# A vision tower kernel: each image's slot laid out as eight bursts and eight gaps, side work dealt over all gaps, projections by halves, maxima rows by four heads, a lead of eight

## The chip, the cores and the metric

The kernel runs on all eight cores of one Trainium2 chip. Each core works on four of the 32 images by itself; nothing is exchanged between cores. The metric is the device time in microseconds of the slowest core. Engines are named as the profile names them: PE (TensorE, the matrix engine; PEld is its weight load), DVE (VectorE), ACT (ScalarE), POOL (GpSimd) and SP (SyncE, which here issues DMAs).

## The reference, cut to what matters

For each 256x256 image: a three-level Haar transform; gates for its bands from small dot products with softmax or sigmoid; the inverse transform; then one attention block and one feed-forward block, each with a residual.

```python
h = tok(x)                     # Haar forward, gates, Haar inverse: 256 tokens of 256
# attention, 16 heads of 16, on layernorm(h); the values are the keys
k = ln(h) @ Wk ; q = ln(h) @ Wq ; v = ln(h) @ Wk
h = h + softmax(q k^T * 256**-0.5) v @ Wo + bo
# feed-forward on layernorm(h): ternary weight, activation clipped
xn = layernorm2(layernorm(h)) * gamma + beta
w_q = clip(round(weight / (mean|weight| + eps)), -1, 1)
g = max|xn|
h = h + (clip(xn * 128 / g) @ w_q) * (g * mean|weight| / 128)
```

All of it is float32. The softmax is computed with its row maximum subtracted.

## The kernel before, in words

All engines run queues of instructions written out by hand, each in its own order; semaphores tie them together. A core's four images are two groups (0 and 1) for the Haar part and four slots for the attention part.

**Ramp** (`ramp()` on each engine, about the first 46 us): loads, Haar and gates of group 0, layer norm of images 0 and 1, their transposes, the key and query projections of image 0 and image 1, and the first `LEAD` = 12 row maxima of image 0. The gate products of group 1 (`gate_product(1, n)`) run on DVE between them.

**Slots.** `slot(t)` runs four times, with 16 heads `h` in each. For each head there are two score computations of 128x512. One, a *piece* (`piece`, L913, into `ps_m`), is queries by keys without a shift, and DVE reduces it to the negated row maximum (`negm`, L725). The other, a *score* (`score`, L934, into `ps_s`), has keys as rows, and its product already holds the maximum, since the maxima rows were copied into the query tensor `qx`; ACT takes its exponential into `prob` (L505). Pieces run ahead of scores by `LEAD` heads. `burst(s, h)` (L949) issues two scores and two pieces, four 32-row tiles side by side on the array; `piece_free` lets a piece start only when the maxima of the two before it are reduced, and a score when the exponentials of the two before are done. So a slot has eight bursts, at even `h`, and what PE does between two bursts is the *gap*. Where pieces run out (the last slot), a burst is four scores.

**How maxima get into qx**: PE transposes the `negm` of eight heads (`maxima_rows`, L897), ACT copies the rows to `mT` (`max_row`), and SP moves them by two DMAs into `qx` (`max_rows`, L294); the first score of those eight heads waits for them.

**Side work of a slot**: `values` (L968, probabilities by values, four heads at a time, into `ps_o`), `keys_by_token` (transposes that make the values), `tokens` (transposes of the attention output), `transposes` of the normalised attention output (`att`), `by_token` (output projection), transposes of `z` for the feed-forward, and for images 2 and 3 their transposes and the projections `project` (keys and queries, two halves of 128 columns each, done together, evacuated 512 wide). DVE holds `plain` (keys out of PSUM), `normalise`, `residual`, the variances, the ternary weight (`ternary`). ACT holds all other copies out of PSUM and both masked copies of keys (`kx`) and queries (`qx`). Steps stand at a fixed `h`, given by if-clauses and by tables in `Slot.__init__`; several are bunched: image 2's transposes and both its projections stand behind burst 7 of slot 0 and burst 0 of slot 1.

**Group 1's inverse Haar transform** hangs on a chain through four engines: DVE `gate_logits(1)`, ACT `gate_exp(1)`, DVE `gate_values(1)`, then ACT scales the bands level by level (`gate_scale`), POOL does the inverse transform of each level, and SP moves the result into `h1` for images 2 and 3 (`token_block_in`). `variance1(2)` on DVE waits for it; it stands at `h` = 12 of slot 0.

**Tail**: the last image's attention output, two feed-forward products, a maximum over everything, and the output.

## Time and profile before

| | us |
|---|---|
| median of 3 runs | 173.91 (173.77 to 174.03) |
| the profiled execution's own time | 174.27 |
| its span on the slowest core (core 6) | 172.2 |
| spans of the eight cores | 169.7 to 172.2 |
| DVE busy | 102.8 |
| PE busy | 123.3 |
| ACT busy | 71.6 |

The span runs from the first to the last instruction on core 6; 2.1 us of the execution's time lie outside it. PE's busy time is made of pipelined matmuls, some of which ran at half clock, so it is no measure of free room. The time is read by stages: ramp, four slots, tail.

### The profile page before, as it was taken

To read this page: it belongs to the slowest core of one execution; us is meant where nothing else is said; L and a number is where in the kernel's file an instruction comes from. 1 tells how busy PE (TensorE), PEld (TensorE's weight loads), DVE (VectorE), ACT (ScalarE), POOL (GpSimd) and SP (SyncE) were. 2 spreads that over 40 slices of the span, in tenths; PEclk is the share of its full clock that TensorE was granted. 3 is DMA by queue.
4 is the path that set the end of the run, shared out by engine and by line. 5 is a ranking of instruction groups with operands and counts; after the bars stand their busy time and mean duration, and the time that the engine had idled before them with its cause. 6 is when DMAs were issued, how large, how long until landed. Compare 5 with 4: busy or idle time off the path is not lost.

```text
span 172.2 us, 3016 instructions; the slowest of 8 cores (169.7 to 172.2 us)
## 1 busy us (share of the span) xinstructions
PE 123.3 (72%) x1088; PEld 83.5 (49%) x1088; DVE 102.8 (60%) x284; ACT 71.6 (42%) x154; POOL 27.5 (16%) x44
## 2 busy tenths in 40 slices
PE   0001997799946786589969669678789687999890
PEld 0001785566634444246546445345545445577770
DVE  1687997788863424741727625566756453248891
ACT  2000400533747435341865263746364574633250
POOL 5000004000025950250200000001050025001100
PEclk9999999999975569956999999999999999999999
DMA  4997031000000050000000000000000000000015
GB/s 142 221 283 294 3 78 44 0 0 4 2 0 0 6 121 3 2 0 4 2 0 5 0 0 5 1 0 6 0 0 6 0 2 6 0 0 4 0 48 198
DMA packets 4046, 6.40 MB, mean 37 GB/s; under 512 B 512, under 2 KB 2624, under 8 KB 3904
## 3 DMA queue, kind: packets, MB, share of 16 engines
q1 hardware_dynamic: 3488, 5.95, 12.0%
q10 hardware_dynamic: 544, 0.26, 0.7%
q8 instruction: 9, 0.15, 0.4%
q14 instruction: 5, 0.04, 0.1%
HBM read 4.05 MB, written 1.05 MB: 30 GB/s over the span
## 4 chain that ended last, share of the span: by engine, by line
PE 48%; DVE 24%; DMA 9%; ACT 8%; issue 6%; SPq 1%; POOL 1%; DVEq 0%; ACTq 0%
PE ps_s L937 20%; DVE negm L725 13%; DMA gw<-gate_w 6%; PE ps_o L979 5%; PE ps_a L878 5%; DVE prob L573 3%; PE ps_a L870 2%; DMA h<-img 2%; PE ps_m L916 2%; PE ps_m L1092 2%; ACT prob L505 2%; PE ps_b L885 2%; ACT qx L405 2%; ACT kx L430 1%; PE ps_a L893 1%
## 5 line engine op out<-in xcount | busy, mean ns | idle before, releaser
L725 DVE TENSOR_REDUCE negm<-ps_m 128x2 f32<-128x512 f32 x58 | 38.0, 687 | 43.1 <-PE ps_m L916 41.4
L505 ACT ACTIVATE prob<-ps_s 128x512 f32<-128x512 f32 x58 | 32.6, 597 | 45.7 <-PE ps_s L937 40.7
L937 PE MATMUL ps_s<-qx,kx 32*128 32x256 f32 x232 | 36.2, 430 | 21.1 <-DVE negm L725 14.5
L937 PEld LDWEIGHTS ps_s<-qx,kx 32*128 32x128 f32 x232 | 23.5, 203 | 30.8 <-ACT prob L505 16.4
L916 PE MATMUL ps_m<-kp,qx 32*128 32x256 f32 x232 | 36.2, 433 | 1.1 <-ACT qx L405 0.8
L916 PEld LDWEIGHTS ps_m<-kp,qx 32*128 32x128 f32 x232 | 21.9, 203 | 1.9 <-issue 1.9
L979 PE MATMUL ps_o<-prob,vaug 128*32 128x256 f32 x256 | 18.4, 408 | 0.0
L1001 PE MATMUL ps_s<-w_attn,ident 128*128 128x256 f32 x40 | 11.6, 452 | 2.5 <-DVE gate L603 2.3
L878 PE MATMUL ps_a<-xnT,w_attn 128*128 128x256 f32 x32 | 9.9, 457 | 2.7 <-ACT attT L405 1.4
L997 PE MATMUL ps_o<-gpart,blk 128*128 128x10 f32 x4 | 0.9, 289 | 14.6 <-DVE gpart L573 14.6
L1001 PEld LDWEIGHTS ps_s<-w_attn,ident 128*128 128x128 f32 x40 | 9.0, 232 | 4.5 <-issue 2.4
L979 PEld LDWEIGHTS ps_o<-prob,vaug 128*32 128x32 f32 x256 | 6.9, 113 | 8.2 <-issue 5.6
L363 POOL TENSOR_SCALAR rs<-mv 128x2 f32<-128x2 f32 x4 | 0.8, 193 | 55.2 <-DVE mv L757 55.2
L878 PEld LDWEIGHTS ps_a<-xnT,w_attn 128*128 128x128 f32 x32 | 6.8, 225 | 5.4 <-issue 1.8
L573 DVE CUSTOM_DVE_ANT_0 prob<-coef,gw 128x48 f32<-128x48 f32 (+3 forms) x20 | 8.4, 470 | 0.5 <-DMA gw<-gate_w 0.4
L878 PE MATMUL ps_b<-xnT,w_attn 128*128 128x256 f32 x32 | 8.0, 389 | 0.0
L997 PEld LDWEIGHTS ps_o<-gpart,blk 128*128 128x128 f32 x4 | 0.9, 250 | 14.7 <-issue 14.6
L405 ACT ACTIVATE qx<-ps_b,parity 128x512 f32<-128x512 f32 (+1 forms) x10 | 5.5, 600 | 5.6 <-PE ps_b L878 5.6
L405 ACT ACTIVATE oT<-ps_o 128x256 f32<-128x256 f32 x16 | 6.3, 391 | 3.1 <-PE ps_o L979 3.1
L405 ACT ACTIVATE xnT<-ps_a 128x512 f32<-128x512 f32 x3 | 1.8, 604 | 12.7 <-PE ps_a L870 12.7
L430 ACT ACTIVATE kx<-ps_a,parity 128x512 f32<-128x512 f32 (+1 forms) x10 | 6.4, 692 | 0.9 <-DVE kp L628 0.8
L878 PEld LDWEIGHTS ps_b<-xnT,w_attn 128*128 128x128 f32 x32 | 5.8, 190 | 1.7 <-issue 1.0
(156 smaller groups left out, 203.1 us busy)
## 6 DMA issues: line engine op xcount, KB each, us to landing
gw<-gate_w SPq DMA_DIRECT2D x1, 1152.0 KB, 10.1
img<-x SPq DMA_DIRECT2D x2, 512.0 KB, 8.3
out<-prob SPq DMA_DIRECT2D x4, 256.0 KB, 2.1
h<-img SPq DMA_DIRECT2D x6, 128.0 KB, 2.8
w_attn<-attn_w SPq DMA_DIRECT2D x1, 512.0 KB, 12.4
w_ffn<-ffn_w SPq DMA_DIRECT2D x1, 512.0 KB, 12.4
w_rows<-rows SPq DMA_DIRECT2D x1, 384.0 KB, 13.6
gw<-gate_w SPq DMA_DIRECT2D x1, 368.0 KB, 6.6
```

The source lines that it names most:

```text
L405: return act.activation(to, from_, ACT.Copy, scale=scale)
L430: last = act.activation(kx[:, i, here, odd], ps[:, 0:size * T].rearrange("p (f t) -> p f t", f=size), ACT.Identity, bias=parity[:, 1 - odd ...
L505: act.activation(flat(prob[:, h % 8]), score_bank(H * i + h)[:], ACT.Exp, scale=SCALE).then_inc(exp_ok, 1)
L573: done = dve.tensor_tensor_reduce(out=junk[:, start:start + size], in0=data, in1=gw[:, start:start + size], scale=1.0, scalar=0.0, op0=ALU ...
L725: dve.tensor_reduce(negm[:, i % 2, half, :, n % HC], scores, AX.X, ALU.max, negate=True).then_inc(max_ok, 1)
L870: last = pe.transpose(ps[:, e * T + c * P:e * T + (c + 1) * P], tile[:, c, e * P:(e + 1) * P], ident[:])
L878: last = pe.matmul(ps[:, here], w_attn[:, 1 - side, e, f * P:(f + 1) * P], xnT[:, i % 2, e], start=(e == 0), stop=(e == EC - 1))
L885: last = pe.matmul(ps[:, c * E:(c + 1) * E], tileT[:, e, c * P:(c + 1) * P], w[:, e], start=(e == 0), stop=(e == EC - 1))
L916: done = pe.matmul(piece_bank(g)[:, c * T:(c + 1) * T], qx[rows, i, half, odd, c * P:(c + 1) * P], kp[rows, i, half], start=True, stop=True)
L937: done = pe.matmul(score_bank(n)[:, c * T:(c + 1) * T], kx[rows, i, half, odd, c * P:(c + 1) * P], qx[rows, i, half, odd], start=True, sto ...
L979: last = pe.matmul(ps_o[j * 2 * D:(j + 1) * 2 * D, 0:T], vaug[:, i, c, HC * (quad // 2) + 2 * j + quad % 2], prob[:, (4 * quad + j) % 8, c ...
L1001: pe.matmul(ps[:, 0:E], ident[:], w_attn[:, 0, 0], start=True, stop=True)
```

## The change

What is different, beyond names:

- `LEAD` is 8, not 12: 8 pieces stand in the ramp and 28 bursts carry pieces, where 12 and 26 did. The last 8 heads, not 12, run in bursts of four scores.
- Image 1's projections, `keys_by_token(0)` and `gate_sums(1)` leave the ramp; small dummy matmuls (`wake`) stand there and in slot 0 (`WARM_SLOT`).
- Every slot has the same table. Behind burst 0: `values` of the last quad, `keys_by_token` of this image, transposes for the next. Behind 1: half a key projection, `tokens`, maxima rows. Behind 2: `values`, half a query projection. Behind 3: `tokens`, half a key projection, maxima rows. Behind 4: `values`, transposes of `att`. Behind 5: half of the output projection, transposes of `z`, maxima rows. Behind 6: `values`, the other half. Behind 7: half a query projection, maxima rows.
- Projections are evacuated 256 wide, and `kx` is made from `kp` in SBUF, not from PSUM.
- Maxima rows go by four heads: 16 transposing steps and 16 DMAs of 4 rows, where there were 8 steps with two DMAs each.
- On DVE all side work stands behind the second reduction of a burst. `ternary` is cut in three. `variance1(2)` moves from `h` = 12 to `h` = 11, `variance1(3)` from 14 to 13. On ACT the three band scalings move from `h` = 1, 2, 3 to 5, 7, 9.
- SP's order: image 2's two token blocks, then maxima rows of image 1, then image 3's blocks.
- In the last slot and the tail: transposes of `z` of image 1 and `variance2` of image 2 move from the tail into the slot.

The core of the diff (removed lines of the slot functions stand in the kernel above):

```diff
-LEAD = 12
+LEAD = 8
+FOURS = H * (NI - 1) + 8
+WARM_SLOT = {0: 1, 8: 1, 10: 2, 12: 1}
...
-def tokens_in(g):
+def tokens_in(g, i):
     sp.wait_ge(rec_ok, g + 1)
-    for i in range(GI):
-        for b in range(CB if g else 1):
-            token_block_in(sp, g, i, b)
+    for b in range(CB if g else 1):
+        token_block_in(sp, g, i, b)
 
 def slot(t):
-    max_rows(sp, t.img(0), 1)
+    max_rows(sp, t.img(0), 2)
+    max_rows(sp, t.img(0), 3)
     if t.s == 0:
-        tokens_in(1)
+        tokens_in(1, 0)
     if t.has(1):
         max_rows(sp, t.img(1), 0)
-
-tokens_in(0)
+    if t.s == 0:
+        tokens_in(1, 1)
+    if t.has(1):
+        max_rows(sp, t.img(1), 1)
...
-def keys(i, f, ps):
+def keys(i, f):
     act.wait_ge(kp_ok, halves_done(i, f))
     for odd in range(2):
-        last = act.activation(kx[:, i, here, odd], ps[:, 0:size * T].rearrange("p (f t) -> p f t", f=size),
-                              ACT.Identity, bias=parity[:, 1 - odd:2 - odd], scale=parity[:, odd:odd + 1])
+        last = act.activation(kx[:, i, f, odd], kp[:, i, f], ACT.Identity, bias=parity[:, 1 - odd:2 - odd],
+                              scale=parity[:, odd:odd + 1])
     last.then_inc(kx_ok, 1)
...
-    keys(0, 0, ps_a)
     queries(0, 1, ps_b)
-    keys(0, 1, ps_a)
+    keys(0, 0)
     max_row(0, 0, ps_s[1])
-    keys(1, 0, ps_a)
-    queries(1, 0, ps_b)
-    evac_values(0)
+    keys(0, 1)
+    max_row(0, 1, ps_s[1])
...
+        if h == 1:
+            if t.has(-1):
+                evac_oT(i - 1, 3)
+            if t.has(1) and t.has(-1):
+                evac_xnT(i + 1, ps_c)
+            evac_values(i)
+        if h == 3:
+            if t.s == 0:
+                gate_exp(1)
+            max_row(i, 2, ps_c)
         if h == 5:
+            evac_oT(i, 0)
+            if t.has(1):
+                queries(i + 1, 0, ps_c)
+            if t.s == 0:
+                gate_scale(1, 2)
+        if h == 7:
+            max_row(i, 3, ps_c)
+            if t.s == 0:
+                gate_scale(1, 1)
+            if t.has(1):
+                keys(i + 1, 0)
+        if h == 7 and not t.has(1):
+            evac_attT(i - 1)
+        if h == 9:
+            if t.has(1):
+                evac_oT(i, 1)
+            if t.s == 0:
+                gate_scale(1, 0)
+            if t.has(1) and t.has(-1):
+                evac_attT(i - 1)
+        if h == 11:
+            if not t.has(1):
+                evac_oT(i, 1)
+            if t.has(-2):
+                evac_zT(i - 2, ps_b if t.has(1) else ps_a)
+            if t.has(1):
+                max_row(i + 1, 0, ps_c)
         if h == 13 and t.has(1):
+            evac_oT(i, 2)
+            keys(i + 1, 1)
+        if h == 15:
+            if t.has(1):
+                queries(i + 1, 1, ps_b)
+                max_row(i + 1, 1, ps_c)
+            else:
+                evac_oT(i, 2)
+
...
+    gate_product(1, 1)
     for g in range(4):
         piece(g)
-    gate_product(1, 1)
     plain(0, 1, ps_a)
-    for g in range(4, 8):
+    for g in range(4, LEAD):
         piece(g)
-    plain(1, 0, ps_a)
     gate_product(1, 2, last=True)
-    for g in range(8, LEAD):
-        piece(g)
-    gate_logits(1)
...
+        if H * i + h + LEAD < H * NI:
+            piece(H * i + h + LEAD)
+        if h == 1:
+            if t.s == 0:
+                gate_logits(1)
+            if t.has(-2):
+                normalised2(i - 2)
+        if h == 3:
+            if t.has(1):
+                plain(i + 1, 0, ps_b)
+            if t.s == 0:
+                gate_values(1)
+            if t.has(-1):
+                normalise(i - 1, 0, ps_a)
+        if h == 5:
+            if t.s == 0:
+                weight_size()
+            if t.s == 1:
+                ternary()
+            if not t.has(1):
+                normalise(i - 1, 1, ps_b)
+        if h == 7 and t.has(1):
+            if t.has(-1):
+                normalise(i - 1, 1, ps_a)
+            plain(i + 1, 1, ps_b)
+        if h == 9:
+            if t.s == 0:
+                weight_mean()
+            if t.s == 1:
+                ternary_rounded()
+            if t.has(-2):
+                size2(i - 2)
+        if h == 11:
+            if t.s == 0:
+                variance1(2)
+            if t.s == 1:
+                ternary_copies()
+        if h == 13:
+            if t.s == 0:
+                variance1(3)
+            if t.s == 1:
+                normalised1(3)
+        if h == 15:
+            if t.s == 0:
+                normalised1(2)
+            if t.has(-1):
+                residual(i - 1, ps_a if t.has(1) else ps_b)
+                variance2(i - 1)
+            if not t.has(1):
+                normalise(i, 0, ps_a)
...
-def maxima_rows(i, half, ps):
-    pe.wait_ge(max_ok, H * i + HC * (half + 1))
+def maxima_rows(i, q, ps):
+    pe.wait_ge(max_ok, H * i + 4 * (q + 1))
+    for c in range(QC):
+        last = pe.transpose(ps[0:4, c * P:(c + 1) * P], negm[:, i % 2, q // 2, c, 4 * (q % 2):4 * (q % 2) + 4],
+                            ident[:])
     last.then_inc(mT_ps, 1)
...
-    if n % HC == 0:
+    if n % 4 == 0:
         pe.wait_ge(kx_ok, halves_done(i, half))
-        pe.wait_ge(mrow_in[i % 2], 64 * (i // 2) + 32 * (half + 1))
-    if score_bank(n) is score_bank(n - 2) and n >= 2:
+        pe.wait_ge(mrow_in[n % H // 4], 16 * (i + 1))
+    if n >= FOURS + 4:
+        pe.wait_ge(exp_ok, n - 3)
+    elif 2 <= n < FOURS + 2:
         pe.wait_ge(exp_ok, n - 1)
...
-    pe.wait_ge(kx_ok, 1)
+    pe.wait_ge(kp_ok, 1)
     project(0, 1, 0, ps_a)
     pe.wait_ge(qx_ok, 1)
     project(0, 1, 1, ps_b)
+    wake(1, ps_o)
+    pe.wait_ge(xnT_ok, 2)
+    maxima_rows(0, 0, ps_s[1])
     first_pieces(4)
     wake(1, ps_o)
-    pe.wait_ge(kx_ok, 2)
-    pe.wait_ge(xnT_ok, 2)
-    for f in range(EC):
-        project(1, f, 0, ps_a)
-    maxima_rows(0, 0, ps_s[1])
-    first_pieces(8)
-    pe.wait_ge(qx_ok, 2)
-    for f in range(EC):
-        project(1, f, 1, ps_b)
-    gate_sums(1)
-    pe.wait_ge(kx_ok, 3)
-    keys_by_token(0)
+    pe.wait_ge(mT_ok, 1)
+    maxima_rows(0, 1, ps_s[1])
+    wake(2, ps_o)
     pe.wait_ge(max_ok, LEAD)
-    pe.wait_ge(mT_ok, 1)
+    pe.wait_ge(mT_ok, 2)
...
+            burst(i, h)
+        if h == 0:
+            if t.has(-1):
+                values(i - 1, 3)
+            else:
+                gate_sums(1)
+            pe.wait_ge(kp_ok, halves_done(i, 1))
+            if t.has(-2):
+                pe.wait_ge(h2_ok, i - 1)
+            keys_by_token(i)
+            if t.has(-1) and t.has(1):
+                pe.wait_ge(mT_ok, quads_done(i, 1))
+                pe.wait_ge(xn_ok, i + 2)
+                transposes(ps_c, xn[:, (i + 1) % 2]).then_inc(xnT_ps, 1)
+        if h == 2:
+            if t.has(1):
+                pe.wait_ge(xnT_ok, i + 2)
+                pe.wait_ge(qx_ok, halves_done(i, 1))
+                project(i + 1, 0, 0, ps_b)
+            if t.has(-1):
+                pe.wait_ge(v_ok, i + 1)
+                tokens(i - 1, 0, ps_a)
+            pe.wait_ge(mT_ok, quads_done(i, 1))
+            maxima_rows(i, 2, ps_c)
         if h == 4:
+            values(i, 0)
+            if t.has(1):
+                pe.wait_ge(mT_ok, quads_done(i, 2))
+                project(i + 1, 0, 1, ps_c)
+            else:
+                pe.wait_ge(qx_ok, halves_done(i, 1))
+                tokens(i - 1, 1, ps_b)
+        if h == 6:
+            if t.has(1):
+                if t.has(-1):
+                    pe.wait_ge(att_ok, 2 * (i - 1) + 1)
+                    tokens(i - 1, 1, ps_a)
+                pe.wait_ge(kp_ok, halves_done(i + 1, 0))
+                project(i + 1, 1, 0, ps_b)
+                pe.wait_ge(qx_ok, halves_done(i + 1, 0))
+            else:
+                pe.wait_ge(mT_ok, quads_done(i, 2))
+            maxima_rows(i, 3, ps_c)
+            if not t.has(1):
+                heads_by_column(i - 1)
+        if h == 8 and t.has(1):
+            values(i, 1)
             if t.has(-1):
+                heads_by_column(i - 1)
+            else:
+                pe.wait_ge(mean_sum, 1)
+                pe.wait_ge(mT_ok, quads_done(i, 3))
+                pe.matmul(ps_c[:, 0:1], ones[:], fs[:, 0:1], start=True, stop=True).then_inc(mean_ps, 1)
+        if h == 10 and t.has(1):
+            if t.has(-1):
+                pe.wait_ge(attT_ok, i)
+                by_token(ps_a, attT, wo, 0)
+            if t.has(-2):
+                pe.wait_ge(kp_ok, halves_done(i + 1, 1))
+                pe.wait_ge(zb_ok, i - 1)
+                transposes(ps_b, z[:, (i - 2) % 2]).then_inc(zT_ps, 1)
+            pe.wait_ge(beta_ok, 1)
+            pe.wait_ge(mT_ok, quads_done(i, 3))
+            maxima_rows(i + 1, 0, ps_c)
         if h == 12 and t.has(1):
+            values(i, 2)
+            if t.has(-1):
+                by_token(ps_a, attT, wo, 1).then_inc(proj_ps, 1)
+        if h == 14 and t.has(1):
+            pe.wait_ge(kp_ok, halves_done(i + 1, 1))
+            if t.has(-2):
+                pe.wait_ge(zT_ok, i - 1)
+            project(i + 1, 1, 1, ps_b)
+            pe.wait_ge(mT_ok, quads_done(i + 1, 0))
+            maxima_rows(i + 1, 1, ps_c)
+        if h in WARM_SLOT and t.s == 0:
+            pe.wait_ge(v_ok, 1)
+            wake(WARM_SLOT[h], ps_a)
+        if h == 8 and not t.has(1):
+            pe.wait_ge(attT_ok, i)
+            pe.wait_ge(att_ok, 2 * i)
+            for c in range(QC):
+                last = by_token(ps_b, attT, wo, c)
+            last.then_inc(proj_ps, 1)
+            values(i, 1)
+            pe.wait_ge(zb_ok, i - 1)
+            transposes(ps_a, z[:, (i - 2) % 2]).then_inc(zT_ps, 1)
+        if h == 12 and not t.has(1):
+            pe.wait_ge(zT_ok, i - 1)
+            tokens(i, 0, ps_a)
+            values(i, 2)
+            for c in range(QC):
+                feed_forward(0, c)```

Two places show the new order. First DVE in slot 0, around the variance of image 2 (`bn<-h`, which waits for the DMA `h1_in2`); `negm` is the reduction of a piece, `fs<-ps_o` or `fs<-ps_c` the weight's mean. Before:

```order
L684 TENSOR_SCALAR fs<-ps_o 128x1 [waits mean_ps]
L725 TENSOR_REDUCE negm<-ps_m 128x2 [waits msc_ps] x8
L702 BN_STATS bn<-h 128x6 [waits h1_in2]
L702 BN_STATS bn<-h 128x6
L705 BN_AGGR mv<-bn 128x2 [waits dve_seq]
L705 BN_AGGR mv<-bn 128x2
L725 TENSOR_REDUCE negm<-ps_m 128x2 [waits msc_ps]
```

And now:

```order
L700 TENSOR_SCALAR fs<-ps_c 128x1 [waits mean_ps]
L745 TENSOR_REDUCE negm<-ps_m 128x2 [waits msc_ps] x2
L722 BN_STATS bn<-h 128x6 [waits h1_in2]
L722 BN_STATS bn<-h 128x6
L725 BN_AGGR mv<-bn 128x2 [waits dve_seq]
L725 BN_AGGR mv<-bn 128x2
L745 TENSOR_REDUCE negm<-ps_m 128x2 [waits msc_ps] x2
L722 BN_STATS bn<-h 128x6 [waits h1_in3]
```

The wait for image 2's tokens stands one reduction earlier, behind burst 5, and the reductions of bursts 6 and 7 are queued behind it.

Second PE in slot 2, a gap with maxima rows (`ps_c<-ident,negm`). Before, behind burst 6:

```order
L916 MATMUL ps_m<-kp,qx 128x256 x2
L900 MATMUL ps_c<-ident,negm 8x128 [waits max_ok,mT_ok]
L900 MATMUL ps_c<-ident,negm 8x128
L885 MATMUL ps_b<-w_ffn,attT 128x256 [waits attT_ok]
L885 MATMUL ps_b<-w_ffn,attT 128x256
L937 MATMUL ps_s<-qx,kx 128x256 [waits max_ok,kp_ok,qx_ok,exp_ok]
```

And now, behind burst 1 (bursts 3, 5 and 7 end in the same way):

```order
L955 MATMUL ps_m<-kp,qx 128x256 x2
L917 MATMUL ps_b<-xnT,w_attn 128x256 [waits qx_ok,xnT_ok]
L917 MATMUL ps_b<-xnT,w_attn 128x256
L1024 MATMUL ps_a<-ident,oT 128x128 [waits oT_ok,v_ok]
L1024 MATMUL ps_a<-ident,oT 128x128
L1024 MATMUL ps_a<-ident,oT 128x128 [waits oT_ok]
L1024 MATMUL ps_a<-ident,oT 128x128
L938 MATMUL ps_c<-ident,negm 4x128 [waits max_ok,mT_ok]
L938 MATMUL ps_c<-ident,negm 4x128
L974 MATMUL ps_s<-qx,kx 128x256 [waits qx_ok,max_ok,kp_ok,exp_ok,mrow_in1,kx_ok]
```

The maxima rows stood at the gap's start, for heads whose maxima were finished a burst before; now they stand at its end, and with a lead of eight they need the maxima of the pieces of this very burst.

## Rows read from the trace of the kernel before

**Rows 1.** Busy time by stretch: slots 0 to 3, then the tail

```profile
core 6: us, PE busy (x) PEld busy (x) DVE busy (x) ACT busy (x) POOL busy (x), PEclk, DMA share, GB/s
46.10:79.85 33.75, 23.78 (x198) 14.14 (x198) 14.83 (x39) 15.19 (x38) 13.20 (x19) 0.70 0.08 17
79.85:109.97 30.12, 24.29 (x249) 15.99 (x249) 16.42 (x34) 17.00 (x34) 1.28 (x1) 0.99 0.01 2
109.97:133.27 23.30, 18.30 (x225) 11.54 (x225) 14.16 (x31) 11.63 (x25) 3.44 (x4) 1.00 0.01 2
133.27:153.59 20.32, 17.06 (x196) 10.55 (x196) 8.35 (x23) 11.00 (x23) 3.44 (x4) 1.00 0.01 2
153.59:172.20 18.61, 13.67 (x83) 11.27 (x82) 13.11 (x33) 5.88 (x12) 1.78 (x4) 1.00 0.16 58
```

**Rows 2.** The chain that ended last, in order of time: start us, us, what

```profile
22.57 3.83 DMA h<-img
...
101.52 1.96 PE ps_a L878 x8
...
109.97 0.48 PE ps_s L937 x2
111.21 1.28 DVE negm L725 x2
112.63 0.48 PE ps_s L937 x2
...
119.08 1.00 PE ps_o L979 x16
120.08 0.59 PE ps_b L987 x4
120.68 0.63 PE ps_a L893 x4
...
132.90 0.44 PE ps_a L870 x4
```

**Rows 3.** Timeline 113 to 143 us: exponentials, then a burst and a gap with maxima rows

```profile
113.76 1.08 ACT L505 ACTIVATE prob<-ps_s 128x512 f32<-128x512 f32 x2 [1.57 <-PE ps_s L937]
...
127.04 0.48 PE L937 MATMUL ps_s<-qx,kx 32*128 32x256 f32 x2 [0.69 <-ACT prob L505]
...
128.11 0.38 PE L900 MATMUL ps_c<-ident,negm 128*8 128x128 f32 x2
...
128.33 1.03 PE L885 MATMUL ps_b<-w_ffn,attT 128*128 128x256 f32 x4
```

**Rows 4.** Busy time by stretch: bursts 0, 1 and 3 of slot 0, each with its gap

```profile
46.10:49.72 3.62, 1.15 (x17) 0.78 (x17) 2.78 (x14) 2.82 (x10) 0.00 (x0) 0.97 0.00 0
49.72:53.68 3.96, 2.61 (x18) 1.81 (x19) 1.73 (x3) 2.08 (x7) 1.36 (x6) 0.50 0.00 0
...
57.35:62.28 4.93, 4.93 (x37) 2.58 (x37) 1.29 (x2) 1.47 (x3) 4.85 (x5) 0.50 0.12 22
```

**Rows 5.** Timeline of ACT, 48 to 56 us: the three band scalings

```profile
49.01 0.90 ACT L405 ACTIVATE coef<-coef,gate 128x16 f32<-128x16 f32 x4 [0.59 <-DVE gate L603]
...
52.29 0.81 ACT L405 ACTIVATE coef<-coef,gate 128x64 f32<-128x64 f32 x3
...
53.48 1.29 ACT L405 ACTIVATE coef<-coef,gate 128x256 f32<-128x256 f32 x3
```

**Rows 6.** Timeline of POOL, 48 to 62 us: the last level of the inverse transform

```profile
55.15 1.26 POOL L269 TENSOR_TENSOR sd<-coef 128x512 f32<-128x512 f32 x1
...
58.94 1.27 POOL L276 TENSOR_TENSOR img<-sd 128x512 f32<-128x512 f32 x1
```

**Rows 7.** Timeline of DVE in the ramp: reductions of pieces 0, 1 and 7

```profile
35.16 1.29 DVE L725 TENSOR_REDUCE negm<-ps_m 128x2 f32<-128x512 f32 x2 [1.56 <-PE ps_s L916]
...
40.73 0.68 DVE L725 TENSOR_REDUCE negm<-ps_s 128x2 f32<-128x512 f32 x1
```

**Rows 8.** Timeline of ACT in the ramp: masked keys, 256 wide

```profile
38.89 1.02 ACT L430 ACTIVATE kx<-ps_a,parity 128x256 f32<-128x256 f32 x2 [0.49 <-DVE kp L628]
```

247 lines of the change are left out of this document (48 added, 199 removed).

## The prediction

> **What bounds the kernel now.** I read the page first, then busy time by stretch, then the chain that ended last, then single gaps in the timeline. By stretch [rows 1], the span of 172.20 us is 46.10 of ramp, 33.75, 30.12, 23.30 and 20.32 for slots 0 to 3, and 18.61 of tail. Three slots do much the same attention work and differ by 10 us, so the question is what the slow ones have that slot 2 has not.
>
> In slot 2 the chain alternates between two engines [rows 2]: scores start at 109.97, two reductions at 111.21, the next burst at 112.63. No engine is busy all the time; a burst and its reductions follow each other, since a piece may start only when the maxima of the pieces before it are out of its bank. That loop is 2.65 us. In it the burst takes PE 1.07 (from 127.04 to the next step's 128.11) [rows 3]; the reductions start at 111.21 and take 1.28, and the hand-over back to PE is the 0.14 from 112.49 to 112.63 [rows 2], so they end 2.5 after the burst's start. Eight such intervals are 21.2 us, the floor of a slot. PE can hide about 1.5 us of side work in each; beyond that the interval is 1.07 plus the side work. Units of side work: `values` 1.00, `tokens` 0.59, keys by token 0.63, four transposes 0.44 [rows 2]; both halves of a projection 1.96, so one half 0.98 [rows 2]; half of the output projection 1.03 [rows 3]. Slots 0 and 1 are longer because work is bunched, because steps wait across engines in the middle of a burst, and because in slot 0 TensorE's granted clock is 0.70 on average [rows 1]: it fell to 0.50, the lower of its two levels, after PE had been busy only 1.15 of 3.62 us in the first burst and its gap, and a gap and burst at that level took 3.96 and 4.93 us [rows 4].
>
> **The change, part by part.** The sum is made on the profiled execution (span 172.20, own time 174.27, which is 0.36 over the median of 173.91).
>
> *Ramp.* The reductions of the first four pieces keep their place (from 35.16, two in 1.29) [rows 7], with a gate product now ahead of them in time that DVE spent idle. The second four ended at 40.73 + 0.60 = 41.33 [rows 7]; they now start some 0.2 later, because four-head maxima rows stand ahead of them on PE: 41.55. Behind them only a second set of maxima rows, its copy and a small `wake` remain, about 1.0. Four pieces, image 1's projections and the values' transposes are gone. Burst 0 starts at 42.55 instead of 46.10: −3.55. Part of this is only moved: two more full bursts come later, and one burst of four scores goes.
>
> *Slots 1 and 2.* Per gap the PE load is: burst 0: 1.07 + 1.00 + 0.63 + 0.44 = 3.14, with waits 3.2; bursts 2 and 6: 1.07 + 1.00 + about 1.0 = 3.1, with waits 3.15; burst 4: 1.07 + 1.00 + 0.44, hidden, 2.65. Behind bursts 1, 3, 5 and 7 the load is at most 1.07 + 0.98 + 0.59, hidden, but the gap ends with maxima rows that need this burst's own reductions. They now stand on the loop between the last reduction and the next burst. Before, two such transposes delayed what followed by 0.22 (128.11 to 128.33) [rows 3]. They never stood behind that wait, so the price is bounded: from 0, if the next burst's waits are hidden behind them, to 0.45, twice the row with another hand-over. I take 0.30: 2.95 per such gap. The slot is 3.2 + 2.95 + 3.15 + 2.95 + 2.65 + 2.95 + 3.15 + 2.95 = 23.95, rounded up to 24.1. Slot 2 loses 0.8 against its 23.30; slot 1 wins 6.0 against 30.12.
>
> ACT is the engine to watch. Two exponentials take 1.08 [rows 3], masked keys of one half 1.02 [rows 8]. Behind burst 3 it gets the maxima rows at 2.9 after the burst's start, copies them and makes keys until about 4.3, when the next exponentials have been due since 2.95 + 1.12 = 4.07. The 0.25 fits the slack of 0.3 that exponentials have. In slot 0 the scalings come on top (0.90, 0.81, 1.29 [rows 5]), and behind burst 3 the delay is about 1.1, of which 0.8 lengthens burst 4's interval.
>
> *Slot 0, without waits for data:* 2.65 + 2.95 + 3.15 + 2.95 + 3.45 + 2.95 + 2.65 + 2.95 = 23.7.
>
> *Slot 0, the chain of group 1.* The gate logits are ready behind burst 0, but ACT takes their exponential only behind the exponentials of burst 1, and DVE the values behind burst 1's reductions: gates at 6.6 us after burst 0's start. The scalings, now at `h` = 5, 7 and 9 behind exponentials and copies, end at about 10.6, 13.0 and 16.8. POOL's last level takes from 55.15 to 60.21, 5.06 us [rows 6]: 22.0. Then SP issues two blocks; in the ramp the same step took 3.83 from issue to the variance [rows 2]: 25.8. `variance1(2)` stands on DVE behind burst 5's reductions, at 17.8. It waits 8 us, and behind it on DVE are the reductions of burst 6. Before, this wait was covered: the chain ended early in slot 0, and slot 0 was long. DVE is free again at 25.8 + 1.0, reduces burst 6 until 28.1, and burst 7 starts at 28.25 rather than 20.7; burst 0 of slot 1 at 31.2. The reason of the whole change, even gaps, is thus undone here by 7.5 us.
>
> The Trainium skill puts this transfer lower: "DMA: Bandwidth & Descriptors", section "Anatomy of one DMA", gives a fixed 2.0 us plus bytes over 436 GB/s (fitted on another engine's queue). For 128 KB that is an estimate of 2.3, with a second block behind it on the queue some 3.0, where the ramp shows 3.83 [rows 2]. By the page the time would be 0.8 lower, 167.3; I keep the row.
>
> *Clock.* In the ramp PE now idles from about 39.3 to 41.6, as long as the gap that preceded the fall before. I expect the lower level around 42 to 46 us. Before, a full stretch of PE work (4.93 of 4.93 busy) was followed by the upper level [rows 4]; the new gaps are dense, so it returns after some 4 us: bounds 0 and 5.2 (two bursts and gaps wholly at the lower level, each costing their PE time again beyond 2.65), taken 1.8. After the DVE wait PE has idled for 7 us and is low again: bursts 7 and 0 at half clock, 2.3, bounds 1.0 and 4.5.
>
> *Slot 3 and tail.* Gaps 2.85, 2.95, 2.7 and 3.4 for the four bursts with pieces; then four scores with 1.07 + 1.96 + 1.00 + 0.5 of side work, 4.6; then 1.07 + 0.59 + 1.00 + 1.96 + 1.00 to the end of the last `values`, 5.7: 22.2, against 20.32. This is where the lead of eight is paid: +1.9 here, against −3.55 in the ramp. The wait for the last maxima rows goes, as their DMA now has a burst of cover. The tail loses four transposes from the chain, 0.44 [rows 2]: 18.1.
>
> *Sum:* 42.55 + (31.2 + 1.8) + (24.1 + 2.3) + 24.1 + 22.2 + 18.1 = 166.35, against 172.20: −5.85. On the median: 168.1 us.
>
> **The rivals.**
>
> *No wait for image 2's tokens.* If the chain of group 1 ends before burst 5's reductions, slot 0 is 23.7, and the second low stretch goes too: 168.1 − 7.5 − 2.3 = 158.3. For it: POOL and the DMA are as free as before. Against it: even with gates at 6.6, 5.06 + 3.83 + the three scalings (3.0) are 11.9 without any queueing, so 18.5 at the very best against 17.8. With half the queueing gone it would be 162.
>
> *ACT becomes late in every slot.* It holds about 18 us of work in 24.1, in strict order, with copies that wait for PE in between. If the delays behind bursts 0, 3 and 7 do not fit the slack but add 0.6 each, and maxima rows cost 0.45, slots 1 and 2 are 2.4 longer each and slot 0 and 3 half of that: +7 at most, +4 likely: 172.1. For it: burst 4 of slot 0 shows the mechanism on paper. Against: in slot 2 before ACT was busy 11.63 of 23.30 [rows 1] and never last for long.
>
> *The lower clock holds through slot 0.* This is the case slower than before. Place: from the ramp's idle stretch through bursts 0 to 4. At half clock each interval is twice its PE time, 4.3 to 6.1 instead of 2.65 to 3.15; five of them add 8 to 10 us, the chain of group 1 moves with them, and the DVE wait stays. Less the 1.8 already counted: 168.1 + 8 = 176. It decides from the point where four more intervals than forecast run low, at 1.5 each. For it: before, the level stayed low over three bursts of slot 0 [rows 4]. Against: it stayed low while PE waited between bursts, and rose once PE did not.
>
> **How the numbers follow.** Forecast 0.62, no wait 0.05 (158 to 162), ACT late 0.20 (172), lower clock 0.10 (176), a mixture that brings nothing measurable 0.03. Two runs of this kernel differ by up to 0.15%, so 0.2% counts as no change. Faster: 0.62 + 0.05 + 0.16 of ACT's 0.20 = 0.83; same 0.03 and 0.01 of ACT's; slower 0.10 and 0.03 of ACT's. The likeliest case's own range is 165.5 to 170.5: maxima rows from 0 to 0.45 make −4.2 to +2.1 over 14 gaps, the clock terms −3.1 to +5.6, not all at once. The range reaches to the middle of the rivals on both sides: 163.0 to 173.0.
>
> **What would show it.** Burst 0 at 42.5; a wait of DVE for the DMA of `h` in slot 0, some 8 us, ahead of `bn`, with PE idle 7 us and the clock low after it; the next burst 0.30 later wherever maxima rows stand; slots 1 and 2 within 24 to 25 us; slot 3 longer than before. The prediction is wrong if no such wait stands there, if exponentials are what PE waits for in most gaps, or if the lower clock covers more than 10 us of slot 0.

## The result, and the profile after

The changed kernel takes 175.21 us (median of five runs, 174.69 to 175.35), the kernel before 173.79 (173.56 to 174.03): a ratio of 1.0058, 95% interval 1.0040 to 1.0077. The chip runs some executions in a slower state, and the ratios count only those in the fast one, so they are not quotients of the medians; by the ratio the changed kernel takes 174.8. The forecast was 168.1 and faster. It is slower by 0.6%, and the time lies outside the range of 163 to 173.

The profiled execution took 175.04 us. Its spans and mean granted clock, core by core:

```profile
core 0: 169.8 us, clock 0.969
core 1: 169.4 us, clock 0.967
core 2: 167.9 us, clock 0.979
core 3: 173.0 us, clock 0.941
core 4: 169.3 us, clock 0.967
core 5: 167.2 us, clock 0.978
core 6: 168.9 us, clock 0.970
core 7: 171.5 us, clock 0.950
```

Before, the spans lay between 169.7 and 172.2. Five cores of eight are now below all of those, but the time is that of the slowest, and the cores now differ by 5.8 us. They run the same program; what differs is mostly the clock, as a kernel below shows.

Busy time of core 3 by stretch, slots 0 to 3 and tail, columns as in [rows 1]:

```profile
43.00:80.41 37.41, 27.60 (x220) 16.32 (x219) 15.70 (x43) 17.75 (x44) 13.21 (x19) 0.78 0.08 16
80.41:108.23 27.82, 25.00 (x245) 15.04 (x245) 16.16 (x36) 16.90 (x36) 1.27 (x1) 0.93 0.01 2
108.23:133.67 25.44, 23.64 (x248) 14.84 (x249) 15.12 (x33) 17.38 (x37) 3.45 (x4) 1.00 0.01 2
133.67:155.83 22.16, 19.49 (x220) 12.17 (x220) 10.76 (x28) 12.49 (x26) 4.32 (x6) 1.00 0.01 1
155.83:173.00 17.17, 13.32 (x82) 10.90 (x78) 12.35 (x29) 5.28 (x11) 0.88 (x2) 1.00 0.17 63
```

Against [rows 1] the ramp won 3.1 us, slot 1 2.3 and the tail 1.4; slot 0 lost 3.7, slot 2 2.1, slot 3 1.8. Slot 0 holds the wait that was forecast. First DVE of core 3, then the chain that ended last, both from the timeline of that stretch:

```profile
72.51 0.76 DVE L722 BATCH_NORM_STATS2 bn<-h 128x6 f32<-128x256 f32 x2 [7.43 <-DMA h<-img]
73.30 0.25 DVE L725 BATCH_NORM_AGGREGATE mv<-bn 128x2 f32<-128x6 f32 x2
73.46 1.26 DVE L745 TENSOR_REDUCE negm<-ps_m 128x2 f32<-128x512 f32 x2
```

```profile
62.61 1.21 ACT coef L411 x3
63.95 1.26 POOL sd L267
...
67.78 1.25 POOL img L274
69.76 2.72 DMA h<-img
```

The last scaling (62.61) releases POOL's last level (63.95 to 69.03), that the DMA, and DVE has idled for 7.43 us when it lands. Burst 7 follows only at 74.86, and the clock is down afterwards (stretches of burst 7 from 76.00, and of slot 1's burst 0 with its gap):

```profile
76.00:80.41 4.41, 3.39 (x19) 1.65 (x11) 1.94 (x4) 2.17 (x5) 1.97 (x2) 0.50 0.02 4
80.41:85.30 4.89, 4.89 (x41) 2.72 (x41) 1.29 (x2) 1.47 (x3) 0.00 (x0) 0.61 0.00 1
```

The second thing is in slot 2, where no data are waited for and the clock is full. A gap with maxima rows on PE, and DVE beside it:

```profile
112.58 1.29 DVE L745 TENSOR_REDUCE negm<-ps_m 128x2 f32<-128x512 f32 x2 [1.20 <-PE ps_m L955]
```

```profile
114.01 0.38 PE L938 MATMUL ps_c<-ident,negm 128*4 128x128 f32 x2
114.57 0.48 PE L974 MATMUL ps_s<-qx,kx 32*128 32x256 f32 x2 [0.17 <-issue]
```

The reductions end at 113.87, the rows start at 114.01, and the next burst starts 0.56 later, not 0.30. Its interval is 3.24, where 2.95 was forecast.

### The profile page after: what moved, and what is told of

It reads as the page before. It is cut to its first block, busy times and chain, and to the rows that moved or that the text cites. A ratio compares the mean times of both kernels' runs of the same rounds, so it can differ in the third digit from the quotient of the medians.

```text
span 173.0 us, 3127 instructions; the slowest of 8 cores (167.2 to 173.0 us)
## 1 busy us (share of the span) xinstructions
PE 131.4 (76%) x1120; PEld 86.4 (50%) x1120; DVE 102.9 (59%) x287; ACT 78.7 (45%) x174; POOL 27.5 (16%) x44
## 4 chain that ended last, share of the span: by engine, by line
PE 59%; DVE 13%; DMA 9%; issue 7%; ACT 6%; POOL 3%; SPq 1%; DVEq 0%; POOLq 0%
PE ps_s L974 19%; PE ps_o L1016 9%; DMA gw<-gate_w 6%; DVE negm L745 5%; PE ps_b L917 5%; DMA h<-img 4%; PE ps_m L955 2%; PE ps_c L938 2%; PE ps_a L910 2%; PE ps_m L1184 2%; ACT qx L411 2%; PE ps_a L923 2%; PE ps_c L917 2%; PE ps_a L931 2%; DVE prob L596 2%
## 5 line engine op out<-in xcount | busy, mean ns | idle before, releaser
L745 DVE TENSOR_REDUCE negm<-ps_m 128x2 f32<-128x512 f32 x60 | 38.7, 687 | 40.8 <-PE ps_m L955 38.5
L974 PE MATMUL ps_s<-qx,kx 32*128 32x256 f32 x240 | 37.9, 436 | 9.6 <-DVE negm L745 5.7
L955 PE MATMUL ps_m<-kp,qx 32*128 32x256 f32 x240 | 37.9, 437 | 1.1 <-ACT qx L411 1.1
L974 PEld LDWEIGHTS ps_s<-qx,kx 32*128 32x128 f32 x240 | 23.5, 203 | 19.0 <-issue 17.8
L955 PEld LDWEIGHTS ps_m<-kp,qx 32*128 32x128 f32 x240 | 22.7, 203 | 1.5 <-issue 1.0
L917 PE MATMUL ps_b<-xnT,w_attn 128*128 128x256 f32 x44 | 13.9, 445 | 0.0
L1038 PE MATMUL ps_s<-w_attn,ident 128*128 128x256 f32 x40 | 11.7, 461 | 2.3 <-DVE gate L626 2.3
L1038 PEld LDWEIGHTS ps_s<-w_attn,ident 128*128 128x128 f32 x40 | 9.3, 239 | 4.1 <-issue 2.4
L938 PE MATMUL ps_c<-ident,negm 128*4 128x128 f32 x28 | 5.8, 291 | 6.8 <-DVE negm L745 6.5
L917 PEld LDWEIGHTS ps_b<-xnT,w_attn 128*128 128x128 f32 x44 | 8.6, 214 | 3.9 <-issue 2.3
L411 ACT ACTIVATE mT<-ps_c 4x256 f32<-4x256 f32 x14 | 5.2, 371 | 9.0 <-PE ps_c L938 9.0
L363 POOL TENSOR_TENSOR h<-h,w_rows 128x512 f32<-128x512 f32 x4 | 5.0, 1266 | 26.6 <-DVE xn L733 26.6
L431 ACT ACTIVATE kx<-kp,parity 128x256 f32<-128x256 f32 x16 | 8.6, 587 | 0.0
L411 ACT ACTIVATE oT<-ps_o 128x256 f32<-128x256 f32 x16 | 6.2, 385 | 4.0 <-PE ps_o L1016 4.0
L722 DVE BATCH_NORM_STATS2 bn<-h 128x6 f32<-128x256 f32 x8 | 3.0, 417 | 7.6 <-DMA h<-img 7.6
```

The lines of the kernel that those rows point to most:

```text
L363: pool.tensor_tensor(h1[:, i], h1[:, i], bo_v, ALU.add).then_inc(bo_ok, 1)
L411: return act.activation(to, from_, ACT.Copy, scale=scale)
L431: last = act.activation(kx[:, i, f, odd], kp[:, i, f], ACT.Identity, bias=parity[:, 1 - odd:2 - odd], scale=parity[:, odd:odd + 1])
L745: dve.tensor_reduce(negm[:, i % 2, half, :, n % HC], scores, AX.X, ALU.max, negate=True).then_inc(max_ok, 1)
L917: last = pe.matmul(ps[:, 0:T], w_attn[:, 1 - side, e, f * P:(f + 1) * P], xnT[:, i % 2, e], start=(e == 0), stop=(e == EC - 1))
L938: last = pe.transpose(ps[0:4, c * P:(c + 1) * P], negm[:, i % 2, q // 2, c, 4 * (q % 2):4 * (q % 2) + 4], ident[:])
```

## The experiments

Thirteen kernels ran. A set of maxima rows is the two transposes of line 938. Intervals are from one burst's start to the next; the interval of a burst is the one that it begins. The diffs show the lines that matter, and "..." stands for what is left out.

**Rows one place later, the chain of group 1 earlier, PE kept busy, and rows with chain together.** First the rows behind the next burst:

```diff
                     if h == 4:
-                        values(i, 0)
+                        maxima_rows(i, 2, ps_a if t.has(1) else ps_c)
+                        values(i, 0)
...
                     if h == 8 and t.has(1):
+                        maxima_rows(i, 3, ps_c)
                         values(i, 1)
```

> Edit: each of the slots' maxima rows goes from the end of its gap, behind the reductions that it needs, to the start of the next gap, behind a burst that has waited for the same reductions anyway. Theory A (the rows stood on the loop at about 0.56 each, not 0.30): intervals that now last 3.24 to 3.27 become 2.7 to 2.8, some 11 of them, so slots 1 and 2 are 1.5 to 2 us shorter each and the time is 169 to 172 (4 to 6 below the changed kernel). Rival B (an interval of 3.2 is ScalarE's or the load of PE, and the rows only fill its idle time): intervals stay at 3.1 or more and the time within 1 us of 175.2.

Measured: 173.78 us (ratio to before 1.0007, 0.9987 to 1.0027), so 1.4 below the changed kernel (0.9 by the ratios), where theory A said 4 to 6. Its mechanism holds: the intervals of bursts 1 and 5 of slot 2 fall from 3.24 to 2.68 and 2.69, so they are neither ScalarE's nor filled by PE. But those of bursts 0, 2, 4 and 6, which PE's work fills, grow by 0.31 each (3.10 to 3.41, 2.66 to 2.97): slot 2 goes from 25.5 to 25.0. A set of rows costs 0.31 where PE is full and 0.56 on the loop. In slot 0, on cores at full clock, burst 6 comes 1.5 earlier, and 0.9 of that goes into the wait for the tokens: its interval grows from about 8.6 to 9.5. And a slot's last interval stays at 3.66 without any rows in it. PE of slot 1's last gap says why:

```profile
104.78 1.13 PE L918 MATMUL ps_b<-xnT,w_attn 128*128 128x256 f32 x4
107.36 0.48 PE L975 MATMUL ps_s<-qx,kx 32*128 32x256 f32 x2 [1.45 <-ACT qx L411]
```

The queries projected in this gap reach the burst through an ACT copy that stands behind two exponentials.

The chain:

```diff
                     if h == 1:
...
+                        if t.s == 0:
+                            gate_scale(1, 2)
                     if h == 3:
-                        if t.s == 0:
-                            gate_exp(1)
                         max_row(i, 2, ps_c)
+                        if t.s == 0:
+                            gate_scale(1, 1)
+                            gate_scale(1, 0)
```

> Edit: the gate logits of group 1 are made at the end of the ramp, their exponential behind the first exponential of slot 0, the gates at step 1 and the three scalings at steps 1, 3 and 3. Theory A (the wait of VectorE for image 2's tokens is set by where ScalarE and VectorE stand in their queues for the gates and scalings, and it brings the second stretch of the lower clock): the last scaling ends 9 us after burst 0 instead of 21, the tokens land at about 18, the wait of 7.4 us is gone or under 1, no low stretch follows it on any core, and the time is 165 to 168. Rival B (the transfer or GpSimd is what is late, in a queue of its own): the wait shrinks by less than half and the time is 171 or more.

Measured: 164.62 us (0.9469, 0.9450 to 0.9488), 10.6 below the changed kernel. On VectorE the variance of image 2 now starts without a wait:

```profile
63.41 0.74 DVE L722 BATCH_NORM_STATS2 bn<-h 128x6 f32<-128x256 f32 x2
```

POOL's last level ran from 54.47 to 59.54, with burst 0 at 43.72. The interval of burst 6 is 2.70 for 8.46, no low stretch follows it, spans are 160.1 to 162.5. That is theory A, a little below its 165; neither the transfer nor GpSimd was late by itself. What is left of the low level stands in burst 0 of slot 0 (4.52 on five cores, 3.55 on three), and a wait of 1.10 for image 3's tokens in burst 7's interval (3.98 for 3.66).

PE kept busy, in the ramp's idle stretch and in front of the burst that waits:

```diff
                 first_pieces(4)
-                wake(1, ps_o)
+                wake(7, ps_o)
...
                         wake(WARM_SLOT[h], ps_a)
+                        if h == 12:
+                            wake(26, ps_a)
```

> Edit: seven instead of one dummy matmul in the ramp's idle stretch before the second set of maxima rows, and 26 more in front of the burst that waits for image 2's tokens, so that PE is busy in both idle stretches; nothing of the waits themselves changes. Theory A (the low stretches on either side come from PE's idle time and cost the slowest core 4 to 6 us): the granted clock is at its upper level on all cores after both stretches, spans of the cores differ by under 1 us, and the time is 169 to 171. Rival B (the lower level comes by some other cause, such as the load of the chip): low stretches stay on some cores and the time within 1 us of 175.2.

Measured: 174.44 us (1.0043, 1.0029 to 1.0058). The clock is as theory A says (0.996 to 1.000 on all cores, spans 171.2 to 172.3), but the dummies outlasted the wait: burst 6's interval is 13.93 on all cores. A dummy takes 0.43 us (25 of them 10.96), and I had sized them by less. With numbers that fit:

> Edit: as the run with 7 and 26 dummy matmuls, but 4 and 13, since one took 0.43 us and the 26 outlasted the wait (interval of burst 6 13.93). Theory A (the low stretches cost the slowest core the difference to its neighbours, the wait stays): interval of burst 6 is 8.6, burst 7 and the next 3.7 and 3.1, every core at the upper level, all spans 165.5 to 167, time 168 to 169.5. Rival B (dummy matmuls cost what they save): 172 or more.

Measured: 168.77 us (0.9712, 0.9687 to 0.9736).

```profile
core 0: 165.7 us, clock 1.000
core 1: 166.2 us, clock 1.000
core 2: 165.7 us, clock 0.998
core 3: 166.6 us, clock 1.000
```

All eight spans lie between 165.6 and 166.6 (half of them shown), burst 6's interval is still 8.46 to 8.70, and nothing but dummies was added. So the lower clock costs this kernel 6.4 us on its slowest core (173.0 to 166.6).

The rows' late place and the chain's early one with the seven dummies of the ramp:

> Edit: late maxima rows, the early chain of group 1 and the seven dummy matmuls in the ramp together (the 26 are left out, since their wait should be gone). If the three prices add (rows 4 to 6, wait 7 and its low stretch 2 to 3, first low stretch 2), the time is 159 to 163. If they cover one another (intervals of slot 0 are bound by ScalarE once scalings stand in its first steps), 164 to 168.

Measured: 165.34 us (0.9513, 0.9492 to 0.9533), worse than the chain alone. Odd intervals are 2.68, but burst 7's of slot 0 is 5.7 to 6.6: SyncE (two rows, then one of VectorE, core 6) issues image 3's tokens only behind the first rows of image 1, which now come later, and `variance1(3)` waits for them.

```profile
63.26 0.56 SPq L299 DMA_DIRECT2D qx<-mT  x1
63.87 2.21 SPq L304 DMA_DIRECT2D h<-img  x2
```

```profile
68.13 0.75 DVE L721 BATCH_NORM_STATS2 bn<-h 128x6 f32<-128x256 f32 x2 [4.34 <-DMA h<-img]
```

**Where the wait stands, and which part of the chain holds it.**

```diff
-                    if h == 11:
-                        if t.s == 0:
-                            variance1(2)
...
                     if h == 13:
                         if t.s == 0:
+                            variance1(2)
                             variance1(3)
```

> Edit: in the changed kernel only the variance of image 2's tokens moves from step 11 to step 13 of VectorE's slot 0, behind the reductions of burst 6. Theory A (the tokens land at a time of their own, and what is queued behind the waiting instruction pays): the wait ends at the same 72.5 us, but burst 7 is out by then; slot 0 ends 2.5 to 3 us earlier, time 172 to 173. Rival B (the wait is only moved, since one more burst cannot go ahead): 175.

Measured: 171.36 us (0.9886, 0.9849 to 0.9922), 3.8 below, a little more than theory A said. Burst 6's interval is 2.70, burst 7's 8.4. The data come when they come; one line moved behind one burst lets that burst's work go ahead.

```diff
                     if h == 3:
-                        if t.s == 0:
-                            gate_exp(1)
                         max_row(i, 2, ps_c)
```

(with the exponential at step 0 and the values at step 1, as in the early chain; the scalings untouched)

> Edit: only the gates of group 1 are early, as in the early chain; the three scalings stay at steps 5, 7 and 9. Theory A (the places of the scalings hold the chain, the gates are ready long before): the last scaling ends at most 0.5 us earlier and the time is within 1 us of 175.2. Rival B (each microsecond of the gates is one of the tokens): the wait shrinks by 3 to 4 us and the time is 171 to 172.

Measured: 173.58 us (0.9996, 0.9977 to 1.0014). Burst 6's interval is 8.46 to 8.65, as in the changed kernel: the scalings' places hold the chain, not the gates. The time is 1.6 us lower by the medians and 1.1 by the ratios, where theory A left 1. That is not in the wait; in its profile fewer intervals are low (slot 0 at most 35.2 on any core, for 37.4), and what decides that I did not settle. Scalings moved without the gates did not run: they need the gates.

**What the 0.56 is.** The next kernels stand on the early chain with four dummies in the ramp. That base did not run by itself, so times are set against it only by estimate; intervals compare with the early chain where the clock is full. Each set transposed twice:

```diff
-                for c in range(QC):
+                for c in (0, 1, 0, 1):
                     last = pe.transpose(ps[0:4, c * P:(c + 1) * P], ...
```

> Edit, on the early chain: each set of maxima rows is transposed twice, four transposes for two, with four dummy matmuls in the ramp. Work is added, nothing else. Theory A (a set costs its transposes at 0.1 each, and the rest of its 0.56 on the loop is the drain and hand-over around them, paid once): intervals that end with rows go from 3.24 to 3.44, slot 2 from 25.5 to 26.2 or 26.3, the time against the same kernel with single rows (163.5 by the early chain less its low clock of 1 us) +2.5 to +3.0, so 166 to 166.6. Rival B (each transpose costs what two now cost by halves, 0.28): intervals 3.8, slot 2 27.7, time 171.

Measured: 164.38 us (0.9453, 0.9432 to 0.9475). Neither: in slot 2 the intervals with rows stay at 3.24 with double the work. Where other work on PE ends the gap, the two more transposes do cost 0.22 (burst 5 of slot 0 from 3.86 to 4.08, burst 3 of slot 3 from 3.43 to 3.65).

```profile
103.04 0.60 PE L936 MATMUL ps_c<-ident,negm 128*4 128x128 f32 x4
103.59 0.48 PE L972 MATMUL ps_s<-qx,kx 32*128 32x256 f32 x2
```

Four transposes for two, and the burst again 0.55 behind their start. Something runs beside them and is longer. What stands between rows and burst in the program is the burst's waits: `exp_ok` for both heads that it scores, `kp_ok`, `qx_ok` and `max_ok` for both pieces, and `kx_ok` and `mrow_in` at every fourth head: 10 behind rows, 8 at the other bursts, as the kernel is written (how the build lays them out was not looked at). All are met by then. Two kernels on the same base, with single rows: one has these waits ahead of the rows, the other waits for each semaphore once, which leaves 6 and 4:

```diff
+                        burst(i, h + 2, True)          # only its waits
                         maxima_rows(i, 2, ps_c)
```

> Edit, on the early chain with four dummy matmuls in the ramp: at steps 2, 6 and 10 the waits of the next burst (all met by then, its last one for the same reductions) stand ahead of the maxima rows instead of behind them; the same instructions else. Twice the transposes had left the interval at 3.24. Theory A (0.56 on the loop is mostly PE working off the burst's eight to ten waits one by one after the rows' own wait has let it go; when they stand ahead, they are worked off while it idles): these intervals fall to 2.85 to 3.0, slot 2 to 24.8, time 161.9 to 162.6. Rival B (it is the switch between the shapes, or the drain of the array): unchanged, 3.24, slot 2 25.5, time 163.5 to 164.4.

```diff
-                for m in heads:
+                for m in heads if not more else ():
                     score_free(m)
-                for m in more:
-                    piece_free(m)
+                if more:
...
+                    if n >= 2:
+                        pe.wait_ge(exp_ok, n)
+                    piece_free(g + 1)
```

> Edit, on the same base: each burst waits once for each semaphore (for the higher of the two values) instead of once for each of its four heads, 4 to 6 waits for 8 to 10; rows stay at the ends. Theory A: intervals with rows lose half of the waits' share, to 3.05, and gaps that PE's work fills lose 0.1 or more too (3.14 to 3.0), slot 2 24.7, time 162 to 162.8. Rival B (the number of waits costs nothing, or the build had merged them): 3.24 and 3.14 as before, time 163.5 to 164.4.

Measured: waits first 162.08 us (0.9343, 0.9317 to 0.9369), few waits 160.47 us (0.9243, 0.9218 to 0.9268), which is 1.5 below the range of its own theory A. Against the early chain on a core at full clock, the stretch from burst 0 of slot 0 to burst 5 of slot 3 is 0.9 shorter with waits first (94.1 for 95.1) and 3.0 with few waits (92.0). The same gap of slot 2, behind burst 1, from the first and then from the second:

```profile
101.56 0.38 PE L936 MATMUL ps_c<-ident,negm 128*4 128x128 f32 x2
101.87 0.48 PE L972 MATMUL ps_s<-qx,kx 32*128 32x256 f32 x2
```

```profile
100.41 0.38 PE L936 MATMUL ps_c<-ident,negm 128*4 128x128 f32 x2
100.75 0.48 PE L972 MATMUL ps_s<-qx,kx 32*128 32x256 f32 x2
```

0.56 with 10 waits behind the rows, 0.34 with 6, 0.31 with none. Four waits less are 0.22, so one is 0.055; 10 of them are 0.55, 6 are 0.33, and two transposes 0.31, four at most 0.55. The three cases and the doubled one (0.31 and 0.22 more) agree with the longer of the two. The price is worked out from two counts in this one gap. The interval with waits first is 3.10 and not less because the rows themselves then start 0.09 later (2.78 after their burst for 2.69). With few waits it is 3.02.

At the slot's end 3.66 becomes 3.33, and there 0.055 does not fit. ACT's copy of the queries ends 3.09 after burst 7's start (with few waits one of its two records is missing, but what follows it on ACT starts at 3.1 in both). The next burst comes 0.57 behind that before and 0.24 now; as written, four waits stood behind the one for the queries and one does now. Three fewer are 0.33, so twice the price, and why is open. Over three slots that is 1.0 us, most of the 1.5 that theory A missed. The filled gaps (3.14) did not move, against what I wrote; my reading is that PE works the waits off there while its array is still busy.

The Trainium skill says, in "Perfetto Trace Analysis", section "Identifying Dependency Chains", that instructions waiting on several engines may get separate semaphore instructions put ahead of them. The runs above fit that and add a price; the rows list no such instruction, and show the time only in part, as "issue" (0.17 of the 0.56 above).

**The last gap, and a version of all of it.** Queries a gap earlier, in place of the output projection's second half:

```diff
                         values(i, 2)
+                        project(i + 1, 1, 1, ps_b)
+                    if h == 14 and t.has(1):
                         if t.has(-1):
                             by_token(ps_a, attT, wo, 1).then_inc(proj_ps, 1)
-                    if h == 14 and t.has(1):
...
-                        project(i + 1, 1, 1, ps_b)
```

> Edit, on the early chain with four dummy matmuls in the ramp: the queries of the second half are projected one gap earlier, in place of the output projection's second half, and copied one gap earlier; maxima rows stay at the ends of their gaps. Theory A (the last interval of a slot waits for ScalarE's copy of these queries, 0.4): it falls from 3.66 to 3.24, slot 2 to 25.1, time 162.2 to 162.8. Rival B (the last interval is long by its maxima rows' wait for ScalarE's copy of the rows before): it stays at 3.6 and the time is 163.5.

Measured: 164.32 us (0.9443, 0.9420 to 0.9465). The interval falls to 3.24 and slot 2 to 25.07, as theory A says, but the time does not follow. Two things take it back. In slot 0 the projection now shares burst 6's gap with `values` and with a dummy that the changed kernel has there, and these fill PE up to the next burst: the interval is 3.57 for 2.70 (core 6).

```profile
64.79 1.07 PE L1014 MATMUL ps_o<-prob,vaug 128*32 128x256 f32 x16
65.80 1.13 PE L915 MATMUL ps_b<-xnT,w_attn 128*128 128x256 f32 x4
66.76 0.59 PE L1036 MATMUL ps_a<-w_attn,ident 128*128 128x256 f32 x2
67.29 0.48 PE L972 MATMUL ps_s<-qx,kx 32*128 32x256 f32 x2
```

And burst 7's gap in slot 0 has nothing left but its rows (PE idles 1.54 before them), and on four cores burst 0 of slot 1 runs low (4.67 to 4.73 for 3.10). Whether the one brings the other is not shown: the next kernel has the same empty gap and stays at the full clock. Cores without it have spans of 159.2 to 160.4, cores with it 161.0 to 162.4.

> Edit: late maxima rows, early chain, four dummy matmuls in the ramp's idle stretch, both token blocks of SyncE ahead of the rows of image 1, and the second half's queries projected one gap earlier (the output projection's second half takes its place, masked keys go one step later on ScalarE). Theory: the last interval of a slot falls from 3.66 to 2.7 (it waited for ScalarE's copy of the queries), slots 1 and 2 are 24.0 to 24.2, slot 0 is 24 to 26 without a wait for tokens, the clock stays up on all cores, time 159.5 to 162. Rival: if ScalarE is what holds the gap ahead, it lengthens by what is won, slots stay at 25, time 163 to 165.

Measured: 158.47 us (0.9123, 0.9099 to 0.9146), better than I said. Its slots:

```profile
44.02:68.65 24.63, 20.70 (x215) 12.50 (x215) 15.11 (x42) 16.85 (x43) 11.99 (x18) 1.00 0.11 23
68.65:93.18 24.53, 22.94 (x245) 14.24 (x245) 15.71 (x36) 16.46 (x38) 2.54 (x2) 1.00 0.01 3
93.18:117.20 24.02, 23.38 (x249) 14.73 (x249) 15.02 (x33) 17.05 (x39) 3.44 (x4) 1.00 0.01 2
```

Slots 0 to 2 are equal within 0.6 us, the clock is full in all three, PE is busy 23.38 of 24.02 in slot 2, and the spans of the cores are 155.0 to 156.6. This is what the change was laid out for. Burst 0 and burst 6 of slot 0 (3.54 and 3.88, for 3.41 and 3.45 in slot 2) still hold one dummy each.

> Edit: the packed version with one wait for each semaphore and burst. Theory A: four to six waits fewer at the head of each burst that follows filled gaps: 3.44 to 3.3, 2.69 stays, slot 2 23.4 for 24.0, time 156.5 to 157.7. Rival B: 158.5 as the packed version.

Measured: 158.10 us (0.9109, 0.9085 to 0.9133): rival B. From burst 0 to slot 3 the two are the same to 0.1 us, and in slot 2 each interval to 0.01. That fits late rows having already taken the waits off the loop.

## Why the prediction was wrong

The sum was 166.35 and the span is 173.0. Step by step, on core 3:

| step | forecast | measured |
| --- | --- | --- |
| burst 0 | 42.55 | 43.00 |
| slot 0 | 33.0 | 37.41 |
| slot 1 | 26.4 | 27.82 |
| slot 2 | 24.1 | 25.44 |
| slot 3 and tail | 40.3 | 39.33 |

**Right:** the ramp; the wait of DVE for image 2's tokens, its place, its releaser and nearly its length (8 forecast, 7.43 found, the tokens later by the same low clock that delayed the reductions); the lower clock on either side of slot 0; the longer slot 3; the tail (18.1 against 17.2, cheaper than said). The transfer took 2.72 in the chain, and 3.48 from POOL's end (69.03) to the variance (72.51), where the forecast had used the ramp's 3.83 [rows 2] for both. The estimate by the Trainium skill, "DMA: Bandwidth & Descriptors", section "Anatomy of one DMA", was 2.3 to 3.0; the chain's 2.72 lies in it. It would have lowered the sum by 0.8, away from the result.

**The term that failed first: "I take 0.30" for a set of maxima rows on the loop.** It measured 0.56 (interval 3.24 for 2.95), above the bound of 0.45. The transposes were priced well (0.31). What the bound left out is that a burst is not one instruction but also its waits: as long as the burst waits last for the reductions, these are worked off while PE idles, and 2.65 hides them. Put another wait for the same reductions ahead, and all of them come after it. That moving them ahead takes 0.56 to 0.31 and four fewer take it to 0.34 is shown; how PE works them off is my reading. The row that the price was read from, 0.22 from rows to the next matmul [rows 3], had no burst behind it. In the same loop the last gap of each slot was given 2.95 and takes 3.66: the forecast let the next burst wait for rows only and not for the queries that ACT copies. In the kernel at full clock, slots 1 and 2 (26.06 and 25.49) are 2.0 and 1.4 over their 24.1, and slot 0 (32.19) 1.0 over its 31.2; with 0.88 for burst 0 and less 0.87 for slot 3 and tail that is 4.35 of the 6.65. In slots 1 and 2 the six other gaps with rows are 2.5 over (0.8 of it in burst 3 of slot 1, 3.78, which I did not trace), the two last gaps 1.4; the even gaps were sized 0.2 too long, and 0.3 had been added in rounding.

**The second: "taken 1.8" and "2.3" for the clock.** 4.1 were booked, 6.4 measured (173.0 against 166.6 at full clock), the other 2.3. On core 3 bursts 0 to 5 of slot 0 took 3.45 more than at full clock where 1.8 was booked, and burst 7 with the next 3.7 where 2.3 was: both inside their bounds, both above what I took; 0.4 came back, as burst 0 was earlier. For a typical core the booking was nearly good: the median core has 169.35 against 165.9, so 3.45. But the time is the slowest core's, and where the level falls differs from core to core: burst 0's interval in slot 0 is 3.48 on core 5 and 5.30 on core 3. For the slowest of eight cores the upper half of the bounds was the better estimate.

**A term put at nothing: the kernel's own dummies in slot 0.** The forecast has none in its intervals. Behind burst 5 (core 3) rows, two dummies and the next burst follow one another:

```profile
65.22 0.38 PE L938 MATMUL ps_c<-ident,negm 128*4 128x128 f32 x2 [1.54 <-DVE negm L745]
65.44 1.03 PE L1038 MATMUL ps_a<-w_attn,ident 128*128 128x256 f32 x4
66.40 0.48 PE L974 MATMUL ps_s<-qx,kx 32*128 32x256 f32 x2
```

At full clock burst 5's interval is 3.83 for 2.95 and burst 0's, which also ends with a dummy, 3.48 for 2.65. Most of it vanished in the wait for the tokens: burst 7 came 28.5 after burst 0, 28.25 forecast. Without that wait it would have shown. A slip besides: the ramp's last reduction is 0.68 long [rows 7], where the sum took 0.60.

Of the rivals, the lower clock through slot 0 gave 176, near the number, but not the case: core 3 was low over bursts 0 and 1 and a little of 2 (5.30, 4.45, 3.47 for 3.48, 3.27, 3.14), four cores over burst 0 alone and three not at all there. ACT was late in one gap per slot, not in every one. "No wait" was priced at 158.3; the early chain, which takes away the wait and the low stretch behind it, got 164.6, since the rows, the last gaps and the dummies of slot 0 stayed.

Was the change good? The even gaps were: with its chain moved by a few lines it is 5.3% faster than before, with all of the above 8.8 to 8.9%. It lost because the scalings were put at the steps 5, 7 and 9 like side work without a due time, and a VectorE instruction in front of the loop needed their result.

## What to carry to other kernels

When work is dealt evenly, do not deal the links of a chain that something on the loop waits for: give these the first places, and move the waiting instruction behind the work that needs nothing from it. Waits that are met still cost time, 0.055 us each in one gap here and about 0.11 in another, when they stand behind another wait on the critical loop; keep one per semaphore, and keep the one that ends last as the last before the work. Count the dummy matmuls that keep PE busy as work of their gap. On eight cores price a stretch that may fall to the lower clock by the worst core, and test it by filling PE's idle time with dummy matmuls of known length: here 4 and 13 of them, and nothing else, were worth 6.4 us.
